# Mamba stage: the B product kept in PSUM and scanned from there, the C product in place, norm scalings and delta times u on GpSimd, the log series begun on ScalarE

### Which function is being tuned?

```python
def _L1_attn_ref(u, W_x, W_dt, b_dt, log_A, D_param):    # u = layernorm(x)
    x_dbl = u @ W_x.T
    delta_r, Bm, Cm = jnp.split(x_dbl, [DT_RANK, DT_RANK + D_STATE], axis=-1)   # 64, 16, 16
    delta = jax.nn.softplus(delta_r @ W_dt.T + b_dt)
    A = -jnp.exp(log_A)
    A_bar = jnp.exp(delta[..., None] * A)
    b_el = delta[..., None] * Bm[:, :, None, :] * u[..., None]
    _, h = jax.lax.associative_scan(combine, (A_bar, b_el), axis=1)   # h[t] = A_bar[t] * h[t-1] + b_el[t]
    y = jnp.einsum('bldn,bln->bld', h, Cm)
    return y + u * D_param
```

### Which lines change?

- `bel` goes to two PSUM banks, in one copy, and the scan reads it there. The B row has one PSUM bank instead of two.
- GpSimd multiplies `h` by the C row in place. The ring of `h` has eight buffers, and the scan waits for the accumulation eight steps back.
- The two scalings of the closing norms, the scaling that makes `u`, and `du = delta * u` are on GpSimd. `du` is double.
- The first two terms of the log series come as a square on ScalarE, and so does the mask of small values, as a Relu; three steps of the series stay on VectorE.
- `prepare` and `finish` are placed into other steps, and the last three accumulations of a sequence are done in the next one's first three steps. The norms of `n` and `l` and the projections use two PSUM banks between them.

```diff
-        du = sb("du", [P, CH, T])
-
-        abar, bel = (pair(k, [P, CH, T]) for k in ("abar", "bel"))
-        DEEP, LAG = 4, 3
-        hst, hc = ([sb(f"{k}{s}", [P, CH, T]) for s in range(DEEP)] for k in ("h", "hc"))
-        crow = [sb(f"crow{s}", [P, T]) for s in range(DEEP)]
-        assert N % DEEP == 0
+        du = pair("du", [P, CH, T])
+
+        abar = pair("abar", [P, CH, T])
+        DEEP, LAG, ROWS = 8, 3, 4
+        hst = [sb(f"h{s}", [P, CH, T]) for s in range(DEEP)]
+        crow = [sb(f"crow{s}", [P, T]) for s in range(ROWS)]
+        assert N % DEEP == 0 and N % ROWS == 0
...
-        B_BANK, C_BANK, L_BANK, ACC_BANK, N_BANK = 0, 2, 3, 4, 6
-
-        names = ("mean cen sq var lnv rstd u proj dr part1 rest half part2 rest2 part3 dtp absz ez log1p poly relu "
-                 "log softplus du brow crow ccopy bel abar h hc acc y "
+        B_BANK, C_BANK, L_BANK, N_BANK, ACC_BANK, BEL_BANK = 0, 1, 2, 3, 4, 6
+        bel = ps[:, BEL_BANK:BEL_BANK + CH]
...
 
             def spread_both(i, b, st):
-                wait(pe, G["bel"], nth(i, b, N, st - 2))
-                spread(b % 2, st, B_BANK + st % 2, "brow")
+                wait(pe, G["bel"], nth(i, b, N, st - 1))
+                spread(b % 2, st, B_BANK, "brow")
...
                 for h in range(CH):
-                    last = nc.tensor.matmul(ps[:, ACC_BANK + h], ident[:], hc[st % DEEP][:, h],
+                    last = nc.tensor.matmul(ps[:, ACC_BANK + h], ident[:], hst[st % DEEP][:, h],
...
-                if st == 1:
+            def prepare(i, n, st, l_live):
+                if st == 0:
                     wait(pe, G["relu"], nth(i, n - 1))
                     sum_channels(nc, ps[:, N_BANK], ones[:], [X[:, i * 2 + n, h] for h in range(CH)]) \
                         .then_inc(G["mean"], 1)
...
-            def finish(i, l, st):
-                if st == 2:
+            def finish(i, l, st, n_live):
+                if st == 3:
                     pe.wait_ge(G["y"], nth(i, l))
+                    if isinstance(i, int):
+                        wait(pe, G["rstd_l"], nth(i, l - 1, 2, 1))
                     sum_channels(nc, ps[:, L_BANK], ones[:], [yb[:, h] for h in range(CH)]).then_inc(G["mean_l"], 1)
-                if st == 10:
...
                 for st in range(N):
-                    if live(b):
-                        if st == 0:
-                            pe.wait_ge(G["part3"], nth(i, b))
-                            spread_both(i, b, 0)
-                        if st < N - 1:
-                            spread_both(i, b, st + 1)
+                    if live(b) and st < N - 1:
+                        spread_both(i, b, st + 1)
+                    if live(n) and st == N - 1:
+                        pe.wait_ge(G["part3"], nth(i, n))
+                        spread_both(i, n, 0)
+                    if live(l) and st < LAG:
+                        accumulate(i, l, N - LAG + st)
+                    if live(b) and st >= LAG:
                         if st == LAG and live(l):
                             pe.wait_ge(G["y"], nth(i, l))
-                        if st >= LAG:
-                            accumulate(i, b, st - LAG)
+                        accumulate(i, b, st - LAG)
                     if live(n):
-                        prepare(i, n, st)
+                        prepare(i, n, st, live(l))
                     if live(l):
-                        finish(i, l, st)
-                if live(b):
-                    for st in range(N - LAG, N):
-                        accumulate(i, b, st)
+                        finish(i, l, st, live(n))
...
                 if st == 10:
+                    act.wait_ge(G["ez"], nth(i, n))
+                    nc.scalar.activation(poly[:], tmp_n[:], ACT.Square, scale=ROOT, bias=limits[:, 0:1]) \
+                        .then_inc(G["square"], 1)
...
+                    nc.scalar.activation(small[:], tmp_n[:], ACT.Relu, scale=-1.0, bias=limits[:, 1:2]) \
+                        .then_inc(G["log1p"], 1)
...
-            def scale_rows(to, x, rstd):
-                return nc.vector.tensor_tensor(to[:], x[:], rstd[:].unsqueeze(1).broadcast_to([P, CH, T]), ALU.mult)
-
-            def series(i, n, k):
-
-                if k == 0:
-                    dve.wait_ge(G["ez"], nth(i, n))
-                    nc.vector.tensor_scalar(small[:], tmp_n[:], LOG_SERIES_BELOW, None, ALU.is_lt)
-                    nc.vector.tensor_scalar(poly[:], tmp_n[:], LOG_SERIES[0], None, ALU.mult).then_inc(G["poly"], 1)
-                else:
-                    dve.wait_ge(G["poly"], nth(i, n, NPOLY, k - 1))
-                    nc.vector.scalar_tensor_tensor(poly[:], poly[:], LOG_SERIES[k], tmp_n[:], ALU.add, ALU.mult) \
-                        .then_inc(G["poly"], 1)
...
-                if st == 6:
-                    dve.wait_ge(G["rstd"], nth(i, n))
-                    dve.wait_ge(G["cen"], nth(i, n))
-                    scale_rows(u[s], cen_n, rstd_n).then_inc(G["u"], 1)
...
-                if st == 15:
+                if 10 <= st < 10 + NPOLY:
+                    if st == 10:
+                        dve.wait_ge(G["square"], nth(i, n))
+                    else:
+                        dve.wait_ge(G["poly"], nth(i, n, NPOLY, st - 11))
+                    nc.vector.scalar_tensor_tensor(poly[:], poly[:], STEPS[st - 10], tmp_n[:], ALU.add, ALU.mult) \
+                        .then_inc(G["poly"], 1)
+                if st == 13:
                     nc.vector.copy_predicated(log1p[:], small[:].bitcast(I32), poly[:]).then_inc(G["log"], 1)
+                if st == 14:
                     dve.wait_ge(G["log"], nth(i, n))
                     dve.wait_ge(G["relu"], nth(i, n))
                     nc.vector.tensor_tensor(delta[s][:], delta[s][:], log1p[:], ALU.add).then_inc(G["softplus"], 1)
-                    dve.wait_ge(G["softplus"], nth(i, n))
-                    dve.wait_ge(G["u"], nth(i, n))
-                    nc.vector.tensor_tensor(du[:], delta[s][:], u[s][:], ALU.mult).then_inc(G["du"], 1)
...
-                if st == 0:
+                if st == 2:
                     dve.wait_ge(G["acc"], nth(i, l, N, N - 1))
                     for h in range(CH):
...
-                    dve.wait_ge(G["mean_l"], nth(i, l, 2, 0))
+                if st in (3, 11):
+                    dve.wait_ge(G["mean_l"], nth(i, l, 2, st // 8))
                     dve.wait_ge(G["y"], nth(i, l))
-                    subtract_mean(cen_l, yb[:], L_BANK).then_inc(G["cen_l"], 1)
-                if st == 8:
-                    dve.wait_ge(G["rstd_l"], nth(i, l, 2, 0))
-                    dve.wait_ge(G["cen_l"], nth(i, l, 2, 0))
-                    scale_rows(cen_l, cen_l, rstd_l).then_inc(G["nrm_l"], 1)
-                if st == 11:
-                    dve.wait_ge(G["mean_l"], nth(i, l, 2, 1))
-                    subtract_mean(cen_l, X[:, i * 2 + l], L_BANK).then_inc(G["cen_l"], 1)
-                if st == 15:
-                    dve.wait_ge(G["rstd_l"], nth(i, l, 2, 1))
-                    dve.wait_ge(G["cen_l"], nth(i, l, 2, 1))
-                    wait(dve, G["z_stored"], i * 32 + 16 * l)
-                    scale_rows(z, cen_l, rstd_l).then_inc(G["znew"], 1)
+                    dve.wait_ge(G["znew"], nth(i, l))
+                    subtract_mean(cen_l, yb[:] if st == 3 else X[:, i * 2 + l], L_BANK).then_inc(G["cen_l"], 1)
...
                 dve.wait_ge(G["brow"], nth(i, b, N, st))
-                wait(dve, G["h"], nth(i, b, N, st - 2))
-                nc.vector.tensor_tensor(bel[st % 2][:], du[:], ps[:, B_BANK + st % 2:B_BANK + st % 2 + 1]
-                                        .broadcast_to([P, CH, T]), ALU.mult).then_inc(G["bel"], 1)
+                wait(dve, G["h"], nth(i, b, N, st - 1))
+                nc.vector.tensor_tensor(bel, du[b % 2][:], ps[:, B_BANK:B_BANK + 1].broadcast_to([P, CH, T]), ALU.mult) \
+                    .then_inc(G["bel"], 1)
 
             def scan(i, b, st):
                 dve.wait_ge(G["bel"], nth(i, b, N, st))
                 dve.wait_ge(G["abar"], nth(i, b, N, st))
-                wait(dve, G["hc"], nth(i, b, N, st - DEEP))
+                wait(dve, G["acc"], nth(i, b, N, st - DEEP))
                 nc.vector.tensor_tensor_scan(hst[st % DEEP][:].rearrange("p h t -> p (h t)"),
                                              abar[st % 2][:].rearrange("p h t -> p (h t)"),
-                                             bel[st % 2][:].rearrange("p h t -> p (h t)"),
+                                             bel.rearrange("p h t -> p (h t)"),
                                              0.0, ALU.mult, ALU.add).then_inc(G["h"], 1)
 
             def step(i, a, live):
                 n, b, l = a, a - 1, a - 2
...
                 for st in range(N):
-                    if live(n) and st == 15:
+                    if live(b):
+                        inputs(i, b, st)
+                    if live(n) and st == 13:
```

(173 more changed lines are left out.)

12 lines of the change are left out of this document (4 added, 8 removed).

### What does the profiler show before the change?

The page is one execution under the profiler, slowest core; times in us unless marked ns, Lnnn a source line. Parts: engine busy times, 40 slices in busy tenths (PEclk is TensorE's granted clock), DMA queues, the critical chain, the costliest instruction groups (busy, mean ns, idle before and its releaser), DMA issues. The chain is left out here.

```text
span 6112.4 us, 65628 instructions
## 1 busy us (share of the span) xinstructions
PE 4922.8 (81%) x21952; PEld 3226.5 (53%) x21952; DVE 4302.8 (70%) x6550; ACT 3098.9 (51%) x5744; POOL 2060.8 (34%) x1092
## 2 busy tenths in 40 slices
PE   6988986888666676666657999999985899989996
PEld 4666664666322222222225666666664666666664
DVE  6888873222499999999966777777755777777773
ACT  4555543333344444444434656665653665665564
POOL 0222222222244444454432333333321343333333
PEclk8999998999788888878878999999997999999998
DMA  1000002000000000000010000000000000000000
GB/s 47 31 24 31 28 21 78 0 0 0 13 4 11 14 10 10 14 10 10 10 58 4 15 13 13 12 15 15 15 8 34 11 18 22 22 15 19 22 18 21
DMA packets 32823, 112.39 MB, mean 18 GB/s; under 512 B 4816, under 2 KB 5776, under 8 KB 32144
## 3 DMA queue, kind: packets, MB, share of 16 engines
q1 hardware_dynamic: 32528, 108.71, 4.9%
HBM read 66.75 MB, written 41.94 MB: 18 GB/s over the span
## 5 line engine op out<-in xcount | busy, mean ns | idle before, releaser
L1141 POOL TENSOR_TENSOR mb_hc<-mb_h,mb_crow 128x1024 f32<-128x1024 f32 x256 | 646.2, 2526 | 816.5 <-DVE mb_h L1108 738.8
L1710 DVE CUSTOM_DVE_ANT_0 tr_work<-tr_ps,tr_mask 128x256 f32<-128x256 f32 (+1 forms) x1024 | 337.8, 386 | 517.5 <-issue 517.5
L869 PE MATMUL mb_ps<-mb_hc,mb_ident 128*128 128x512 f32 x1024 | 572.5, 690 | 152.5 <-POOL mb_hc L1141 152.5
L1108 DVE TENSOR_TENSOR_SCAN mb_h<-mb_abar,mb_bel 128x1024 f32<-128x1024 f32 x256 | 678.3, 2649 | 4.7
L1571 ACT ACTIVATE tr_work<-tr_work,tr_nmax 128x256 f32<-128x256 f32 (+1 forms) x1024 | 480.7, 471 | 348.2 <-DVE tr_nmax L1710 346.6
L1908 POOL TENSOR_TENSOR tr_work<-tr_work 128x512 f32<-128x512 f32 x256 | 328.0, 1302 | 725.1 <-DVE tr_work L1739 725.1
L947 ACT ACTIVATE mb_abar<-mb_delta,mb_a 128x512 f32<-128x512 f32 x256 | 184.8, 722 | 566.2 <-DVE mb_h L1108 340.3
L869 PEld LDWEIGHTS mb_ps<-mb_hc,mb_ident 128*128 128x128 f32 x1024 | 216.5, 216 | 388.8 <-POOL mb_hc L1141 203.7
L565 POOL TENSOR_TENSOR rw_k2l<-rw_k2f,rw_k2h 128x1024 fp32r<-128x1024 f32 x64 | 168.2, 2629 | 734.9 <-ACT rw_k2h L354 734.9
L1851 POOL TENSOR_TENSOR tr_hidl<-tr_work,tr_hidh 128x512 fp32r<-128x512 f32 x192 | 246.0, 1295 | 436.2 <-ACT tr_hidh L1600 431.5
L1101 DVE TENSOR_TENSOR mb_bel<-mb_du,mb_ps 128x1024 f32<-128x1024 f32 x256 | 306.3, 1197 | 100.7 <-PE mb_ps L857 100.0
(11 more groups left out here) (272 smaller groups left out, 12297.4 us busy)
## 6 DMA issues: line engine op xcount, KB each, us to landing
rw_xin<-x_dram SPq DMA_DIRECT2D x16, 512.0 KB, 3.5
rw_xo<-x_dram SPq DMA_DIRECT2D x16, 512.0 KB, 3.5
x_rw<-rw_xo SPq DMA_DIRECT2D x16, 512.0 KB, 2.6
X<-x_rw SPq DMA_DIRECT2D x16, 512.0 KB, 3.3
x_mid<-X SPq DMA_DIRECT2D x16, 512.0 KB, 2.6
z_mid<-mb_z SPq DMA_DIRECT2D x16, 512.0 KB, 2.6
tr_zin<-z_mid SPq DMA_DIRECT2D x16, 512.0 KB, 3.3
z_next<-tr_zf SPq DMA_DIRECT2D x16, 512.0 KB, 3.1
```

Source lines behind the costliest of these rows:

```text
L869: last = nc.tensor.matmul(ps[:, ACC_BANK + h], ident[:], hc[st % DEEP][:, h], start=st == 0, stop=st == N - 1)
L1108: nc.vector.tensor_tensor_scan(hst[st % DEEP][:].rearrange("p h t -> p (h t)"), abar[st % 2][:].rearrange("p h t -> p (h t)"), bel[st % 2] ...
L1141: nc.gpsimd.tensor_tensor(hc[st % DEEP][:], hst[st % DEEP][:], crow[st % DEEP][:].unsqueeze(1).broadcast_to([P, CH, T]), ALU.mult).then_in ...
L1710: nc.vector.tensor_tensor_reduce(prob[:, n, first:], both_banks[:, n, first:], mask[:, first:], -1.0, 3.0e38, ALU.add, ALU.min, nmax[:, n: ...
```

### What were the times without the change?

| what | value |
| --- | --- |
| median of 3 runs | 6102.95 us (6102.06 to 6107.08) |
| the profiled execution, its own time and its span | 6114.18 us, 6112.4 us |
| busy over the span: PE, DVE, ACT, POOL | 81%, 70%, 51%, 34% |
| first and last scan of the Mamba stage start at | 1657.6 us, 3139.8 us |
| DVE operations once in a sequence, each 128 x 1024: `u` scaling, `cen_l` scaling, `z` scaling, `du`, `small`, start of `poly` | 2.53, 1.94, 1.22, 1.23, 2.01, 0.68 us |
| DVE, one of the four further steps of `poly` | 1.88 us |
| tenths of DVE in the page's slices of the stage (152.8 us each) | 9 in nearly all |
| granted TensorE clock, 2100 to 2600 us | 0.84 of full speed |

### What was expected?

VectorE was taken to bound the Mamba stage, busy 87.5 of 95 us a sequence. Terms 11.5 + 4.8 + 7.1 - 1.6 - 7.5 - 2 = 12.3 us, over some 15.5 sequences 190 us: 5,912 us, range 5,825 to 5,990.

### Did it help?

Faster: a run takes 4.2% less time than it did.

The changed kernel takes 5850.4 us (5846.35 to 5852.79) against 6105.0 us, a ratio of 0.9582 with a 95% interval of 0.9565 to 0.9598: faster by 4.2%, 255 us. The profiled execution has a span of 5848.7 us.

What follows compares the result with a forecast made beforehand.

Steps and rivals of the forecast that it cites:

- The scan from PSUM: Mamba stage: with one operand in PSUM the scan holds 2.29 us instead of the mean 2.59, saving 4.8 us a sequence.
- The work that left VectorE: Mamba stage: scalings, du, mask, series start and one series step leave VectorE, saving 11.5 us a sequence.
- The idle time ahead of the B product: VectorE's 7.1 us a sequence of idling, with TensorE held by a late u, mostly goes.
- The waits for the means: Three mean sums in the same step as their subtractions: 2.5 us of waiting each, 7.5 us a sequence given back.
- collisions with the series and the sum of delta: GpSimd's four added operations of some 2.4 us meet these VectorE operations: 2 us a sequence given back.
- the single chain of B row, product and scan: Without a second buffer these become one chain: about 0.1 us a step, 1.6 us a sequence given back.
- The two ways to end slower: PSUM scan 3.49 us every step, or TensorE's 66 us on the chain: 20 us a sequence more, about 6,230 us; slower 0.05.

### Why was the prediction right in direction and range, and short by a quarter?

**The cause.** The Mamba stage was bound by VectorE, and VectorE lost time in two ways: 11.5 us of work in a sequence that other engines now do, and waits behind GpSimd's work that the profile counts as VectorE's busy time. The change took both. With the B product alone put back from PSUM to SBUF the kernel took 6074.7 us, so 224 of the 255 us won were lost again: this is the largest single cause that was measured. This price holds in the changed order, where GpSimd carries five operations a sequence besides the multiplies (one before), and where buffers are single; the parts of the change do not add up. Each from the changed kernel, the time grew by 51 us with the scalings and delta times u put back on VectorE, by 110 us with the whole series put back, and by 52 us when only the next B product was put ahead of the operations that follow the scan in five of the 16 steps, as it stood before the change. The four losses make 437 us, more than the gain, so none of them is a share of it. The C product in place, the eight buffers of `h` and the accumulations moved into the next sequence were not put back alone.

**The scan from PSUM.** The prediction had it fall from a mean of 2.59 us to 2.29 for 4.8 us a sequence. It fell to 2.286 in every one of the 256 scans (2.285 to 2.289): 4.9 us. The Trainium skill, "SBUF — State Buffer", section "SBUF: two separate sides", states that VectorE and GpSimd share one pair of SBUF ports under an exclusive lock, and that an instruction with two SBUF inputs takes part in it. The traces agree: with one input in PSUM a scan beside GpSimd's multiply of 2.36 us took 2.29 us; with the B product put back in SBUF, a scan that started 1.22 us into such a multiply took 3.29.

**The work that left VectorE.** The prediction had 11.5 us a sequence, by the durations before the change, and none of it remained on VectorE. Some of it was waiting too: where the same operations stood right behind a scan, with the scalings or the series put back, a scaling took 1.20 us (the one for u 2.53 before, the one for `cen_l` 1.94), the mask 0.67 (2.01) and a step of the series 1.20 (1.88), 4.1 us less in all.

**The idle time ahead of the B product.** The prediction had 7.1 us mostly gone, put down to a late u on TensorE. Only 4.84 us of it stood behind u's projections; 2.23 us stood behind the mean sum of X, for which TensorE had waited 6.48 us on GpSimd's sum into X. 2.0 us are left, of which 1.3 is a wait for `du`, now made on GpSimd behind its multiply; that wait was not in the sum.

**The waits for the means.** Predicted as three of 2.5 us, 7.5 us a sequence; they are 3.6, 1.8 and 2.5, together 7.9 us. Before the change VectorE did not wait there, as the sum on TensorE stood one step ahead of its subtraction and now stands in the same one; that the placement costs them follows from this and was not tested alone.

**The step that failed: what GpSimd's added operations do to the rest.** The prediction charged 2 us a sequence for collisions with the series and the sum of delta. The operations that the change left as they were got 5.4 us a sequence shorter instead: the three steps of the series went from 1.88 to 1.20 us each (2.0 us), the sum of delta from 3.21 to 1.20 (2.0) and the second rest from 2.00 to 0.66 (1.3). I had counted how busy GpSimd is, where what decides these waits is mostly who starts first. The changed order puts one such operation directly behind the scan; GpSimd's multiply waits for the same scan's signal and starts about 0.2 us later, and then it is GpSimd that waits, off the limit. Putting the next B product ahead of these operations again, in five steps and with nothing else changed, lengthened the five operations concerned by 5.7 us a sequence. The same section of the Trainium skill, "SBUF: two separate sides" in "SBUF — State Buffer", says that the one that starts first holds the ports for its whole instruction. The traces agree there, with one exception told in the last section: the second rest took 2.00 us behind the multiply and 0.66 us ahead of it.

**The sum.** 11.5 + 4.9 + 5.1 - 7.9 + 5.4 = 19.0 us a sequence. The stage became 16.3 us a sequence shorter, so 2.7 us were given back elsewhere, where the prediction had 1.6 us for the single chain of B row, product and scan. The B product takes 1.225 us instead of 1.196, 0.5 us a sequence. Nearly all the rest lies between one VectorE instruction and the next. Over twelve sequences in the middle of the stage, VectorE's durations and the waits that its timeline shows add up to 2.5 us more than a sequence takes before the change, since most neighbouring records overlap by some 0.08 us, and to only 0.2 us more now, which makes 2.3 us. In a step with nothing in between, the product now starts 2.39 us behind the start of the scan where it started 2.21 us behind it before, and a scan always starts about 1.25 us behind its product. That the single buffers cause this fits the rows and was not tested by itself.

The prediction's net, 12.3 us a sequence, was short by about a quarter. The collisions alone were 7.4 us off (5.4 won where 2 were charged); errors the other way, 2.0 us on the idle time, 1.1 on the chain and 0.4 on the means, hid nearly half of that, so the total came nearer than its worst term by luck.

**The two ways to end slower.** The prediction named a scan from PSUM of 3.49 us, and TensorE on the chain at a low clock. The scan took 2.286 us, and VectorE waited 0.3 us a sequence for the B row. The mean granted TensorE clock from 2100 to 2600 us was 0.92 of full speed, where it was 0.84 before; what that gave the waits for TensorE was not separated.

### What carries over to other kernels?

When VectorE is the limit and GpSimd works beside it, look for one operation with two durations in the trace: in these traces the longer one held a wait, and it is booked as busy time. Keep one operand of the limiting operation in PSUM, or put the VectorE operation that GpSimd can hold directly behind the instruction that releases GpSimd, and only one such operation in a step. Before charging more work on GpSimd to VectorE, ask which of the two starts first.

### What did the runs show of the hardware that was not expected?

- A step's second operation can fall behind GpSimd even if the first lasted 0.67 us: with the whole series on VectorE its start, second behind the mask, took 2.85 us instead of 0.68, though it reads a single tensor from SBUF. Two SBUF inputs are thus not the whole condition. At 0.68 us for 1024 elements in a row it is nearly twice as fast as the 1.20 us of an operation on two tensors. The Trainium skill ("SBUF — State Buffer", section "Who interferes with whom") names `tensor_scalar` among those that can take both ports in a fast mode; the two durations agree.
- The predicated copy takes part as well: 1.35 us ahead of the multiply, 2.48 us when it started behind it.
- The wait goes both ways: GpSimd's sum into X took 4.94 us in the kernel before, and 2.35 now that the scan reads PSUM. Before, it started 0.6 us ahead of the end of the second rest, and a scan of 2.28 us followed that directly.
- So starting earlier did not always win: that scan went ahead of a sum into X that, by its record, had started 0.5 us before it, while the start of the series, in the first point, lost to a multiply. Which of the two goes next when GpSimd already waits stays open.
